# Transposing the previous unit's probabilities later in the job order of an attention and mixture-of-experts kernel

**Profile.** How to read it: one execution, slowest core, us unless ns; L and a number is a source line. 1 busy time by engine, 2 the same in 40 slices (tenths; PEclk the granted TensorE clock), 3 DMA queues, 4 the chain that set the end, 5 groups by cost and what they waited for, 6 DMA issues and landing times. The chain is left out here.

```text
span 902.1 us, 20117 instructions
## 1 busy us (share of the span) xinstructions
PE 761.8 (84%) x7857; PEld 570.2 (63%) x7857; DVE 516.8 (57%) x1132; ACT 427.2 (47%) x704; POOL 211.0 (23%) x209
## 2 busy tenths in 40 slices
PE   3699989988998999799989989998996897199980
PEld 2376857766675868576766757685765664076660
DVE  5966767663767676466767565676764641021222
ACT  2556455444737453555556445645542452034420
POOL 8421212110203121110312121121211207501541
PEclk9979999998999999999999999999997898599995
DMA  7212222220223232022322221222220721301327
GB/s 207 57 32 61 61 62 49 48 59 3 52 55 81 50 65 54 14 50 48 71 48 55 51 50 33 60 58 66 47 49 1 252 108 55 113 22 44 105 70 201
DMA packets 65446, 60.10 MB, mean 67 GB/s; under 512 B 7462, under 2 KB 59340, under 8 KB 65228
## 3 DMA queue, kind: packets, MB, share of 16 engines
q1 hardware_dynamic: 63308, 54.57, 24.9%
q0 software_dynamic: 2048, 4.26, 1.4%
HBM read 15.82 MB, written 12.71 MB: 32 GB/s over the span
## 5 line engine op out<-in xcount | busy, mean ns | idle before, releaser
L317 POOL TENSOR_TENSOR p_wide<-probs,mask_sort 128x384 f32<-128x384 f32 x48 | 77.7, 1619 | 382.2 <-DVE probs L686 382.2
L894 PE MATMUL work<-xn_cur,w_qkv 128*128 128x512 f32 x256 | 132.7, 633 | 5.9 <-DVE r_exp L630 2.9
L828 PE MATMUL ps_e<-ident,p_wide 128*128 128x128 f32 (+1 forms) x512 | 70.1, 281 | 26.1 <-POOL p_wide L317 26.1
L828 PEld LDWEIGHTS ps_e<-ident,p_wide 128*128 128x128 f32 (+1 forms) x512 | 58.0, 140 | 51.0 <-POOL p_wide L317 42.4
L847 PEld LDWEIGHTS ps_o<-p_t,vals 128*64 128x64 f32 (+1 forms) x2048 | 67.5, 141 | 33.3 <-ACT p_t L561 30.7
L1177 ACT ACTIVATE h_t<-ps_h,cols 128x512 f32<-128x512 f32 x64 | 43.8, 687 | 92.5 <-PE ps_h L1375 57.0
L561 ACT COPY p_t<-ps_e 128x1024 f32<-128x1024 f32 (+1 forms) x64 | 64.7, 1011 | 39.0 <-PE ps_e L828 38.4
L743 DVE COPY keys_t<-work 128x512 f32<-128x512 f32 x48 | 52.3, 1089 | 50.6 <-PE work L931 48.3
L847 PE MATMUL ps_o<-p_t,vals 128*64 128x64 f32 (+1 forms) x2048 | 75.1, 228 | 3.4 <-ACT p_t L561 3.4
L538 ACT COPY q_diag<-work 64x512 f32<-64x512 f32 x128 | 74.1, 579 | 6.4 <-PE work L894 4.9
L568 ACT COPY att_t<-ps_o 128x512 f32<-128x512 f32 x64 | 37.5, 586 | 81.0 <-PE ps_o L847 81.0
(11 more groups left out here) (192 smaller groups left out, 1230.0 us busy)
## 6 DMA issues: line engine op xcount, KB each, us to landing
vals<-v_nat SPq DMA_DIRECT2D x192, 64.0 KB
vals<-v_re SPq DMA_DIRECT2D x192, 64.0 KB
vals<-v_nat SPq DMA_DIRECT2D x48, 80.0 KB
disp<-blank SPq DMA_DIRECT2D x1, 2112.0 KB, 7.5
xe_all<-disp SPq DMA_DIRECT2D x8, 264.0 KB, 4.6
x_sb<-in_x_dram SPq DMA_DIRECT2D x4, 512.0 KB, 7.3
base<-base_tmp SPq DMA_DIRECT2D x8, 256.0 KB, 2.6
moe<-blank SPq DMA_DIRECT2D x1, 2048.0 KB, 14.6
```

The source lines that it names most:

```text
L317: return engine.tensor_tensor(p_wide[:, g0 * n:g1 * n].rearrange("p (a m b) -> p a m b", m=shape[1], b=shape[2]), view(probs, 0, P, g0 * k ...
L828: last = nc.tensor.transpose(ps_e[0:n, g * P:g * P + P], p_wide[:, g * n:g * n + n], ident[:, :])
L894: nc.tensor.matmul(free_bank(step), w_qkv[:, o:o + P], xn_cur[:, b * SEQ:(b + 1) * SEQ], start=True, stop=True).then_inc(work_full, 1)
```

**Starting point.**

- time, median of 3 runs: 884.72 us (882.4 to 886.5)
- span of the profiled execution: 902.1 us
- TensorE busy (matmul): 761.8 us, 84%
- TensorE busy (weight load): 570.2 us, 63%
- VectorE busy: 516.8 us, 57%
- ScalarE busy: 427.2 us, 47%
- GpSimd busy: 211.0 us, 23%

**Computes.**

```python
# x: (8, 512, 128), float32 throughout
y = layernorm(x)
q = y @ w_q; k, v = split(y @ w_kv)             # 16 heads of 64
# heads 0-3: local attention, buckets of 8 tokens that see the bucket before and after
# heads 4-15: sinkhorn attention over 64 buckets of 8 tokens
feats = concat([bq.sum(2), bk.sum(2)], -1)
R = softmax(relu(einsum('bud,bdv->buv', feats, W)))
bk_r = einsum('buv,bvtd->butd', R, bk); bv_r = einsum('buv,bvtd->butd', R, bv)
attn2 = softmax(einsum('buie,buje->buij', bq, concat([bk_r, bk], 2)) * dh ** -0.5)
sink_out = einsum('buij,buje->buie', attn2, concat([bv_r, bv], 2))
x = x + concat([local_out, sink_out]) @ w_out + b_out
# then: layer norm, a top-1 gate over 8 experts (capacity 512), expert MLPs, a residual MLP,
# both mixed by a softmax of two coefficients, added to x
```

**Modification.** In units 1, 2 and 3 of a chunk, the transposes of unit u-1 ("to keys") stand in the list ahead of the last projection job, where they stood behind the first half of the jobs. The softmax step of unit u keeps its place among the jobs where there are four or five of them (behind the third), and stands behind the first job where there are two (it stood behind both). In every case "softmax u" is now ahead of "to keys u-1" in the list, where it was behind it. The order of TensorE's own steps is the same as before where a unit has two jobs. The last chunk of the last turn has a list of its own, which is not touched, and the transposes of a chunk's fourth unit keep their place among the `q` jobs.

```diff
@@ -127,7 +127,8 @@
             steps.append(("scores", u))
             if k:
                 h = len(jobs) // 2
-                steps += jobs[:h] + [("to keys", u - 1)] + jobs[h:h + 1] + [("softmax", u)] + jobs[h + 1:]
+                m = min(h + 1, len(jobs) - 1)
+                steps += jobs[:m] + [("softmax", u)] + jobs[m:-1] + [("to keys", u - 1)] + jobs[-1:]
                 steps.append(("values", u - 1))
             elif c:
                 steps += [("out", c - 1, 0), ("out", c - 1, 1), ("softmax", u)] + jobs
```

**Predicted.** TensorE was taken to bound the attention turns. 27 us in the first three chunks and 7 us in the fourth made 34 us, less some 6 us of vanished waits: 912 us predicted, range 892 to 932 us.

**Effect.** New time over old: 1.0425, so slower.

The changed kernel took 921.38 us (median; 913.42 to 926.39) against 885.61 us for the kernel before: a ratio of 1.0425, 95% interval 1.0372 to 1.0478. It is slower. In the profiled executions the attention accounts for most of it: the products with the values of the last unit start at 693.19 us before and at 723.96 us after, 30.8 us later. The granted clock from 64 us to there is 0.99 of full speed before (64 to 693 us) and 0.98 after (64 to 724 us).

The account below looks back on a forecast made before the run.

Parts of the forecast that it names:

- That one job isn't enough to hide the copy: Attention units where VectorE is free at once: only one job left to hide ScalarE's copy, 0.3 to 0.9 us lost.
- The mean of 0.75 us: Loss taken per unit over 36 units of the first three chunks of four turns: 27 us.
- That the exponential, put ahead of the copy, holds it for 2.4 us in unit 10: ScalarE, second turn: copy waits behind unit 10's exponential, products start at 322.2 instead of 319.80, 2.4 us later.
- The fourth chunk: Three turns: VectorE's sort matrix delays exponential and copy; products 4.7 us later, about 2.3 returned, 7 us in all.
- The vanished waits: TensorE's waits for GpSimd before the transposes, 26.1 us in 28 waits: some 6 us paid back by later transposes.

**Why the prediction was right on the time and wrong on where it goes.**

The forecast was 912 us, slower, within 892 to 932 us, a loss of 27 us; measured were 921.38 us against 885.61 us, a loss of 35.8 us.

**The main cause.** With the transposes ahead of the last job, ScalarE's copy of their result (1.01 us) starts when one job of 0.6 to 0.9 us is left on TensorE, and the products with the values wait for it. Waits for this copy went from 3.4 to 39.6 us, with 6.0 us more put down to a DMA; where the copy was halved, such a wait shrank from 6.9 to 3.5 us, so it is the copy's too. It takes no more than one of the change's two parts to make the copy late: with the transposes late and ScalarE's copy still ahead of the exponential the kernel took 910.72 us, and with ScalarE's new order alone, the transposes in their old place, 927.27 us, both against 881.89 us. With the exponentials left out of both kernels, so that only the place of the transposes and the copy was left to act, the changed one still took 39.1 us more (896.29 against 857.22 us). Halving the copy's columns gave 20.0 us of that kernel back, 25.2 us in its attention; 15.3 of these are in those units of the first three chunks whose transposes were moved, 5.1 in units that the change leaves as they were, and 5.3 in the last chunks.

**That one job isn't enough to hide the copy** was in the forecast, as an estimate of 0.3 to 0.9 us per unit. The step holds: in the pair without exponentials the products wait 0.36 us in a unit of four jobs and some 0.9 us in one of five. The mean of 0.75 us on which the sum was made was met by luck: most moved units lost 0.8 to 0.9 us there, but in two of three 0.39 us of it were another wait, which the forecast didn't have (below).

**That the exponential, put ahead of the copy, holds it for 2.4 us in unit 10** was wrong. After the change the exponential ended at 331.48 us, the transposes at 331.52, and the copy started at 331.55. The products of unit 9, forecast 2.4 us later, added 0.80 us to the delay of unit 8's (12.82 - 12.02). The step that failed took TensorE's and VectorE's times in the old trace as fixed: VectorE got to unit 10's scores 2.1 us after their end in the old trace (318.27 against some 316.1 us), but 0.5 us after their end with the change (328.60 against 328.1), and the exponential was done when the transposes were. Some 0.9 us of this came from TensorE, whose scores of unit 10 were that much later behind those of unit 9. The other 0.75 us came from the changed order itself: unit 9's exponential no longer stood behind a copy and ran 0.8 us sooner after its scores, and with it all that VectorE does before it turns to unit 10. A run with the transposes late but the copy ahead of the exponential had the products of units 8, 9 and 10 just as late, within 0.1 us. The Trainium skill, in "PSUM — Partial Sum Buffer", section "Engine vs sequencer instructions", says that ScalarE's queue is strictly first in, first out. The traces agree: with ScalarE's new order alone, it sat idle for 1.11 us, the last 0.9 of them with the transposes finished and their copy behind another step, and the kernel took 927.27 us.

**The fourth chunk** was forecast with 4.7 us at unit 13, of which 2.3 would be given back, 7 us over three turns. Measured: a jump of 4.6 us with 2.1 returned by unit 14 in the second turn, and 7.8 us in all; with the old order in this chunk alone 7.4 of them are gone, and the kernel took 911.31 us. There the exponential does wait, for VectorE's sort matrix, and the copy behind it. But without exponentials, where the jump is absent, the chunk still adds 4.4 us in three turns, and with the transposes late and the copy kept ahead of the exponential, where the jump is 1.6 us, it adds 6.5. So the jump is not all of it, and how it divides is open.

**A term was missing.** Without the transposes between them, the third of four jobs waits until ScalarE has emptied the first one's bank: 7.1 us in 24 waits, 7.1 or 7.2 in every run with late transposes, and 0.39 us of each such unit in the pair without exponentials. The Trainium skill, in "Perfetto Trace Analysis", section "Matmul Optimizations", advises to make use of all 8 PSUM banks. The jobs here rotate over two, while the scores and the transposes hold two each and the products one; no run gave the jobs more.

**The vanished waits were undersized.** The forecast let 6 of the 26.1 us of waits for GpSimd go; 20.7 us went, down to 5.4. For the later place of the transposes, to which the forecast gave it, its size was near: with that alone, the copy kept ahead of the exponential, 6.4 us went and 19.7 stayed. What it left out is that ScalarE's new order shortens them more: with that alone, the transposes in their old place, 4.6 us stayed. In the pair without exponentials these waits were 9.6 us in both kernels, and the attention lost 38.6 us instead of 30.8; how much of this difference is the missing gain isn't shown. The undersized gain and the missing cost partly offset each other, so it is luck that the sum came out near.

**What stays open.** The attention gives 30.8 of the some 36 us. The rest lies in the feed-forward part, which has the same instructions: from the start of the last unit's products to the end it took 197.5 us in the profile after, and between 187.2 and 198.0 us in the other runs' profiles, so it varies by more than the 5 us in question. The profile before had 208.9 us there, with one wait of 25.4 us in its chain, and with 902.1 us it is longer than any of the four measured times of that kernel (882.4 to 894.42 us); the two profiled spans therefore differ by less than the medians.

**What to carry to other kernels.**

A step that another engine must copy out before its result can be used wants its place in TensorE's order counted from both ends: enough independent work ahead of it for its input, and enough behind it for the copy (here 1.27 us from the start of the last job to the products, one job being 0.9 us). A block of other work between jobs that share two PSUM banks is also what hides the emptying of a bank, so taking it out makes a new wait. Where one list orders all engines, moving an entry moves it in every queue: read the new order of each engine, and which of its steps waits longest.

**What the runs showed of the hardware.**

A wait of TensorE named after a DMA can be another engine's: the 6.9 us put down to the load of the values in the changed kernel with the softmax's exponentials left out became 3.5 us when only ScalarE's copy was halved. ScalarE's copy of half the columns took 0.59 us against 1.01 us, so by an estimate from these two 0.17 us of it (2 x 0.59 - 1.01) does not shrink with the width. And in the two kernels without exponentials the granted clock of the attention was 1.00 before and 0.99 after the change. The changed one had 0.79 in two stretches of 8 us, at 374 to 382 us and at 392 to 400 us, the start of a turn, where the score products took 1.72 us instead of 1.23 us. Idle time of TensorE alone doesn't explain the fall: ahead of the first stretch the two kernels had idle times of 2.13 and 2.15 us, ahead of the second 1.78 and 1.91 us against 1.78 and 1.56 us, and the kernel before kept its full clock at both. A few of the 38.6 us are this, and a few of the 30.8 us with the exponentials in can be, where the clock up to the last unit's products was 0.99 before and 0.98 after.
